# Moving the row product and the transposes to the first two groups of a tile's round

**Trace summary.** How to read it: one execution, slowest core, us unless ns; L and a number is a source line. 1 busy time by engine, 2 the same in 40 slices (tenths; PEclk the granted TensorE clock), 3 DMA queues, 4 the chain that set the end, 5 groups by cost and what they waited for, 6 DMA issues and landing times. The chain is left out here.

```text
span 3777.0 us, 68164 instructions
## 1 busy us (share of the span) xinstructions
PE 3634.7 (96%) x19110; PEld 2465.1 (65%) x19111; DVE 2407.1 (64%) x7268; ACT 1687.3 (45%) x3026; POOL 1671.5 (44%) x1419
## 2 busy tenths in 40 slices
PE   6499999999989999999999899999999999999999
PEld 5255555555544444444444388888888888888888
DVE  8977777777512222235555577777777777777776
ACT  3455555555401111100000066666666666666665
POOL 5333333333100000011111277777777777777776
PEclk9699999999989999999999999999999999999999
DMA  6132332232243333344545310000000000000002
GB/s 184 37 89 88 100 92 88 88 105 88 86 171 136 136 136 136 119 166 175 175 175 175 116 57 0 0 0 0 0 0 0 0 0 0 0 0 0 0 0 68
DMA packets 183002, 281.82 MB, mean 75 GB/s; under 512 B 120117, under 2 KB 163311, under 8 KB 164132
## 3 DMA queue, kind: packets, MB, share of 16 engines
q1 hardware_dynamic: 140788, 178.41, 14.6%
q10 hardware_dynamic: 27936, 98.18, 6.8%
q0 software_dynamic: 14224, 4.59, 0.8%
HBM read 184.44 MB, written 96.66 MB: 74 GB/s over the span
## 5 line engine op out<-in xcount | busy, mean ns | idle before, releaser
L1723 PE MATMUL h_ps<-w_scan,zt 128*128 128x256 f32 x5880 | 1407.6, 379 | 0.0
L1723 PEld LDWEIGHTS h_ps<-w_scan,zt 128*128 128x128 f32 x5880 | 1052.0, 190 | 108.4
L1654 DVE SCALAR_TENSOR_TENSOR state<-h_ps,zrs,b_up 128x256 f32 (+1 forms) x1421 | 623.2, 474 | 386.2 <-PE h_ps L1723 380.9
L1689 POOL TENSOR_TENSOR h<-h,state 128x1792 f32<-128x1792 f32 x210 | 837.8, 3990 | 2.6 <-ACT h L1620 2.6
L794 PE MATMUL f_acc<-h_split,strip 128*128 128x512 f16 x2401 | 593.3, 380 | 1.3 <-DVE h_split L740 1.0
L873 ACT ACTIVATE strip<-win_ps 128x588 f16<-128x588 f32 (+1 forms) x539 | 343.7, 639 | 456.9 <-PE win_ps L782 456.6
L1633 ACT ACTIVATE z<-h 128x1792 f32<-128x1792 f32 x210 | 356.7, 1699 | 416.4 <-POOL h L1689 416.4
L1379 PE MATMUL acc<-state,strips 128*128 128x512 f16 x2401 | 528.4, 380 | 13.0 <-DMA strips<-count_tab 13.0
L1379 PE MATMUL acc<-h_split,strips 128*128 128x512 f16 x2401 | 520.7, 380 | 6.5 <-DMA strips<-count_tab 5.4
L1669 DVE BATCH_NORM_STATS2 zst<-z 128x6 f32<-128x256 f32 x1470 | 498.9, 411 | 7.8 <-ACT z L1633 7.8
L1441 ACT ACTIVATE low<-acc 128x256 f32<-128x256 f32 x98 | 37.7, 384 | 999.1 <-PE acc L1379 999.1
(11 more groups left out here) (193 smaller groups left out, 2721.6 us busy)
## 6 DMA issues: line engine op xcount, KB each, us to landing
strips<-count_tab SPq DMA_DIRECT2D x98, 1568.0 KB, 6.6
count_tab<-strip ACTq DMA_DIRECT2D x49, 1568.0 KB, 5.7
ev<-key_tab SPq DMA_DIRECT2D x686, 2.0 KB, 1.7
ev<-key_tab POOLq DMA_DIRECT2D x392, 2.0 KB, 4.6
resid_tab<-yb ACTq DMA_DIRECT2D x49, 128.0 KB, 6.6
resid<-resid_tab SPq DMA_DIRECT2D x1, 6272.0 KB, 20.8
x_in<-in_x_dram ACTq DMA_DIRECT2D x48, 128.0 KB, 6.8
xs<-in_x_dram ACTq DMA_DIRECT2D x6, 896.0 KB, 17.1
```

Of the source, the lines that this page charges most:

```text
L1654: last = v.scalar_tensor_tensor(scan_h[:, bass.ds((sh % G) * TS + i, 1), :].rearrange("p a d -> p (a d)"), h_ps[j][:, a * D:(a + 1) * D], ...
L1689: nc.gpsimd.tensor_tensor(h2[:, u, :, :], h2[:, u, :, :], scan_h[:, bass.ds((k % G) * TS, TS), :], ALU.add).then_inc(h2_done, 1)
L1723: last = nc.tensor.matmul(h_ps[j][:, a * D:(a + 1) * D], zt[:, u, 4 * j + 2 * a + c, :], w_scan[:, c, :], start=c == 0, stop=c == KC - 1)
```

**Starting point.**

| what | value |
|---|---|
| time, median of 3 runs (lowest to highest) | 3777.35 us (3776.95 to 3778.37) |
| the profiled execution: time; span | 3778.72 us; 3777.0 us |
| mean granted clock of TensorE, share of full speed | 0.983 |
| busy: TensorE matmul / VectorE / ScalarE / GpSimd | 96% / 64% / 45% / 44% |
| count matmuls, whole run (line 782) | 2156, 368.4 us busy |
| accumulation matmuls of the fused stage (line 794) | 2401, 593.3 us busy |
| row product (line 805), 330 to 1000 us | 148, 38.0 us busy |
| transposes (line 814), 330 to 1000 us | 74, 14.1 us busy |

**Task.**

```python
row = concat([src, loop]); col = concat([dst, loop])
norm = dinv[row] * dinv[col]
for i in range(3):
    h = x @ W[i]
    msg = h[row] * norm[:, None]
    h = segment_sum(msg, col, num_segments=n) + b[i]
    h = (h - mean(h)) * rsqrt(var(h) + 1e-5) * gamma[i] + beta[i]
    x = relu(h)
```

**Change tried.** The row product moves from behind group 3 to behind group 0, the transposes from behind group 4 to behind group 1. On ScalarE, the copy of the transposed rows moves from group 5 to group 3, and the copy of the product's high half from group 6 to group 1, where it follows the copy of `f_low`. Which tile each of them handles in a round stays the same.

```diff
@@ -797,7 +797,7 @@
                                 if done == T:
                                     last.then_inc(strip_done, 1)
                             t = k - 4
-                            if g == 3 and is_tile(t):
+                            if g == 0 and is_tile(t):
                                 pe.wait_ge(xt_copied, T + t + 1)
                                 if late(t, 1):
                                     pe.wait_ge(lo_made, T + t)
@@ -806,7 +806,7 @@
                                                             start=c == 0, stop=c == KC - 1)
                                 last.then_inc(prod, 1)
                             t = k - 3
-                            if g == 4 and is_tile(t):
+                            if g == 1 and is_tile(t):
                                 pe.wait_ge(xr_made, t + 1)
                                 if late(t, 1):
                                     pe.wait_ge(xt_copied, T + t)
@@ -844,7 +844,7 @@
                         if g == 3 and is_tile(k - 1) and late(k, 1):
                             store(k - 1, 1 - u)
                         t = k - 3
-                        if g == 5 and is_tile(t):
+                        if g == 3 and is_tile(t):
                             act.wait_ge(x_turned, T + t + 1)
                             if late(t, 1):
                                 act.wait_ge(prod, T + t)
@@ -853,7 +853,7 @@
                                                             ACT.Relu, scale=cols2[:, 0, 0, c:c + 1], bias=cols2[:, 0, 1, c:c + 1])
                             last.then_inc(xt_copied, 1)
                         t = k - 4
-                        if g == 6 and is_tile(t):
+                        if g == 1 and is_tile(t):
                             act.wait_ge(prod, T + t + 1)
                             nc.scalar.activation(row(h_ab[1], t)[:, 0:D], h_ps[:, 0:D], ACT.Copy,
                                                  scale=scale_up[:, 1, bass.ds(t, 1)]).then_inc(hi_made, 1)
```

**Effect.** New time over old: 0.9971, so close to no change.

The changed kernel takes 3767.2 us (median of 9 runs, 3766.43 to 3768.6), the kernel before 3777.46 us beside it (3776.95 to 3780.79). The ratio is 0.9971, 95% interval 0.9962 to 0.9979: 10.3 us less. The profiled spans are 3765.3 and 3777.0 us, and the granted clock is 0.983 in both. The last count matmul starts at 1007.9 us after and at 1019.4 us before, so the difference is there when the fused stage ends.

The account below looks back on a forecast made before the run. TensorE was taken to set the pace in the fused stage. Its 0.49 us gap less a 0.2 to 0.3 us wait left 0.25 us for some 45 tiles, 11 us: 3766 us, range 3757 to 3775.

Parts of the forecast that it names:

- The hole: At a tile's start TensorE waits for ScalarE's eviction of group 0's count buffer, losing 0.49 us a tile.
- The cost: Row product behind group 0 waits until VectorE's low part has read the buffer it overwrites; 0.2 to 0.3 us.
- The sum: Over some 45 tiles with counts and a product, 0.25 us left for each: 11 us gained.
- ScalarE's earlier copies: ScalarE gets its two copies earlier in the round, where about a microsecond of slack was seen.
- The way to a slower kernel: VectorE's low part lags more, the wait reaches 0.7 us a tile: 9 us more, 3786 us; slower, chance 0.05.

**Why the prediction was right.**

**The main cause.** The change gains because it puts 1.09 us of other TensorE work between a tile's first counts and the counts that need group 0's buffer back. Before, TensorE ran eight count matmuls in a row at a tile's start and then stood still until ScalarE had evicted the first buffer; this is the hole that the change fills. The round of a tile falls from 17.95 to 17.74 us; over the 45 rounds that have both counts and a product this is 9.5 us of the 10.3 us measured (3777.46 to 3767.2 us). The gain is not larger because the moved product has to wait in its turn, for VectorE: 0.27 us a tile.

**The hole was forecast at 0.49 us a tile; it measured 0.48 us.** The prediction took it from the starts of the rows, not from the idle time of 0.31 us that the trace gave, since ends of matmuls are modelled. The two kernels below that fill the hole without a new wait have rounds of 17.47 us, 0.48 us below the 17.95 us of before.

**The cost was forecast at 0.2 to 0.3 us a tile, for the product's wait until VectorE has read the product of the tile before out of the same buffer; it measured 0.27 us** (17.74 - 17.47). With that read taken earlier, into time in which VectorE was idle, and nothing else altered, the kernel took 3755.32 us. With the product one group later and the transposes one group earlier it took 3755.59 us. Beside them, the kernel with TensorE's moves alone, whose rounds are those of the change, took 3766.8 us: the wait costs some 11 us. In a round it takes back 0.27 of the 0.48 us, more than half of what the filled hole gives. In the changed kernel the cost has two parts: the product starts 0.13 us late in one tile and 0.22 us in the next (726.01 against 725.26 + 0.53), and the following counts come 0.97 and 0.94 us after its start where they come 0.86 us after it without the wait. VectorE's lag itself is 0.08 us of this in either tile. The rest had been put in as an estimate, for the wait's latency and for weights that couldn't be loaded ahead, and it came: the first weight load starts 0.05 and 0.11 us after the read's end, and only 0.00 and 0.03 us ahead of the product, where it is 0.13 us ahead (719.25 against 719.38) in the kernel with the product one group later.

**The sum was a little off in its parts.** It had 0.25 us a tile, 11 us in all; the rounds gained 0.21 us, 9.5 us. The sum took the cost near the middle of its own range, and it lay at 0.27. The remaining 0.8 us are well inside the interval of the ratio, which leaves 8 to 14 us. In the two profiled executions the changed kernel is already 1.3 us ahead before its first row product (the last hot keys of a tile start at 210.31 us, 211.61 us in the kernel before); in the four other kernels this lead is 0.3 to 1.8 us, and its cause stays open.

**ScalarE's earlier copies were said to cost nothing, with a microsecond of slack.** With the copies put back to their old places the kernel took 3766.8 us, ratio 0.9966 (0.9954 to 0.9979), like the whole change. The round is 17.74 us with them and without them. Neither a gain nor a cost can be seen.

**The way to a slower kernel,** a wait of 0.7 us a tile, did not come. The low part is bound to TensorE's own last counts of the round before: the hot keys (0.77 us), the rows (0.41 us) and the low part (0.48 us) follow them in the same time before and after. In the kernel before the low part ended 0.09 us after the moment at which the moved product would want to start (715.93 against 715.84), in the kernel after 0.08 us after it (708.17 against 708.09).

**A second buffer for the product was not tried.** The two kernels at 3755 us take the wait away by order alone. The product's buffer is one of the eight buffers of 512 columns that the stage holds (four for counts, two for the accumulation, one for the transposes, one for the product). The Trainium skill, "PSUM — Partial Sum Buffer", gives eight banks of 2 KiB per partition under "Specifications (TRN2)", and says under "PSUM bank collisions raise a hardware error" that two engines must not touch one bank in the same 32 partitions at once. By that, no ninth buffer is to be had, and the free half of the product's bank would not help. No run here shows it. Whether the half that the transposes leave free in their own buffer could serve in turn was not tried either.

**What to carry to other kernels.**

Where the busiest engine stands still in front of a reused buffer, take the loss from the starts of its instructions, and look for work of the same engine whose inputs are long ready: 0.22 us of transposes alone here brought as much (3768.32 us) as 1.09 us of transposes and product (3767.2 us), because the product's own output buffer came free just too late. That the two came out equal is chance: with the transposes alone 0.26 us a tile of the hole stayed open, and with both pieces 0.27 us a tile went to the wait. Before work is moved forward, write down for each of its operands, and for the buffer that it overwrites, when it becomes free in the old trace. If one comes late, be it by 0.08 us as here, put that piece second, or move the reader that frees it into idle time of its engine.

**What the runs showed of the hardware.**

In the changed kernel a wait that made the row product start 0.13 us late cost 0.24 us, since the product behind it was slower too: its matmuls took 401 ns in the mean, from 379 ns before. In the tile that starts at 708.22 us it is the first of the four matmuls that is longer, 0.48 us where the first one takes 0.38 us without the wait. The rows by form, 330 to 1000 us, of the kernel after (busy us, mean ns of one, idle before and its releasers):

```profile
L805 PE MATMUL f_h_ps<-w_gnn,f_xt 128*128 128x256 f32 x152 | 42.4, 401 | 1.3
...
L805 PEld LDWEIGHTS f_h_ps<-w_gnn,f_xt 128*128 128x128 f32 x152 | 25.7, 189 | 14.7 <-issue 7.3 <-DVE state L751 5.5
```

and of the kernel with the transposes behind group 0 and the product behind group 1, which has no such wait:

```profile
L805 PE MATMUL f_h_ps<-w_gnn,f_xt 128*128 128x256 f32 x156 | 39.9, 378 | 0.0
...
L805 PEld LDWEIGHTS f_h_ps<-w_gnn,f_xt 128*128 128x128 f32 x156 | 27.2, 188 | 3.5
```

The weight loads are as long as before (189 and 188 ns). What is lost is the overlap: in the kernel after, the first load and its matmul stand at the same time, 708.22; without the wait the load starts at 719.25 and the matmul at 719.38.

VectorE and TensorE see the end of the low part at different times: VectorE starts its next instruction at 708.09, 0.40 us after the low part's start, and TensorE, which overwrites the buffer that it reads, at 708.22, behind its end at 708.17. The Trainium skill, "Perfetto Trace Analysis", section "Optimizing Scalar/DVE Operations", says that the last part of an instruction's latency, the acknowledgement of its writes, overlaps with the next instruction; this trace agrees as to the overlap, 0.08 us; that it is the acknowledgement which overlaps, it doesn't show.

Tiles alternate in the kernel after: 17.68 and 17.80 us from product to product (335.82, 353.50, 371.30). In the longer ones the load starts 0.11 us after the low part's end, in the shorter 0.05 us, and the profile puts the longer ones down to "issue". What these 0.06 us are is open; without the wait they are not there.
